# Graph block: turned probabilities spread by four transfers, later products with them, two alternating PSUM banks

## What was changed

VectorE now turns the probabilities in 32x32 blocks, in two instructions of eight heads each, into a new buffer `flip`, reading every fourth column. Four transfers of 256 KB per slot then spread 32 partitions each over all 128 partitions of `probT`, seen as `by_block`. TensorE's transposes and ScalarE's copies of `probT` are gone from the slots; the last two graphs keep them. Of the normalisation VectorE keeps the upper eight heads, ScalarE does the lower eight. The products with the probabilities move from the end of the slot to after the k projection of the next slot, for graph t-2. The banks `ps_a` and `ps_b` swap roles from slot to slot. The queue of SyncE is unrolled and not a loop any more.

```diff
+        flip = sb("flip", [P, QUADS, HEADS, BLK])            # QUADS 4, BLK 32, HALF 8
+        by_block = probT[:, :, :].rearrange("p h n -> p (h n)").rearrange("p (i h n) -> p i h n", i=QUADS, h=HEADS)
 # SyncE, slot t, b = t - 1
+                    wait(sp, flipped, 2 * b + 2)
+                    wait(sp, pv_done, b)
+                    for q in range(QUADS):
+                        sp.dma_start(by_block[:, q, :, :], flip[BLK * q:BLK * q + BLK, :, :, :]).then_inc(exchanged, 16)
                     wait(sp, residual_added, b)
...
-            run_slots(sp, slot, -4)
+            run_slots_unrolled(slot, -4)
 # TensorE, slot t
+                ps_x, ps_y = (ps_a, ps_b) if u % 2 == 0 else (ps_b, ps_a)
                 def scores():
-                    wait(pe, probT_copied, C * (t - 1))
-                def turn(c):
-                    for h in range(HPC):
-                        last = pe.transpose(ps_heads[c][:, h * P:(h + 1) * P],
-                                            prob[:, pv_mod(u, -1, 2), HPC * c + h, :], ident[:, :])
                 def times_v(c):
-                    b = t - 1
+                    b = t - 2
+                        wait(pe, exchanged, 16 * QUADS * (b + 1))
-                                  v[:, pv_mod(u, -1, 4), col:col + HD], probT[:, HPC * c + h, :], True, True)
+                                  v[:, pv_mod(u, -2, 4), col:col + HD], by_block[:, :, HPC * c + h, :], True, True)
-                project("q", u, ps_a)         # waited for squared, t - 4
+                project("q", u, ps_x)         # waits for residual_added, t - 2
-                project("k", u, ps_b)         # waited for residual_added, t - 2
+                project("k", u, ps_y)         # waits for squared, t - 4
+                for c in range(C):
+                    times_v(c)
                 v of graph t + 2 into ps_x
-                turn(0) ... turn(3)
                 adj_times_x1()
                 project_out()                 # into ps_y
                 expert_product()              # into ps_x
                 route()
-                all_times_v()
 # ScalarE, slot t
-                round_oT(t - 2)
                 exps(t - 1, pv_mod(u, -1, 2), HEADS // 2, HEADS)
-                copy_projected(0, u, ps_a)
-                copy_projected(1, u, ps_b)
+                copy_projected(0, u, ps_x)
+                normalise_lower()             # 8 x activation Copy 128x128, scale=inv_sum, after zero_rows_out
+                copy_projected(1, u, ps_y)
+                round_oT(t - 2)
                 copy of v
-                for c in range(C):
-                    copy_turned(c)
 # VectorE, slot t
-                oT_lo of graph t - 2
                 bias of graph t
                 wait(dve, exp_done, b + 1)    # b = t - 1
+                wait(dve, flipped, 2 * b)
                 inv_sum
-                    dve.tensor_tensor(prob[:, p2, :, :], ...).then_inc(normalised, 1)
+                    dve.tensor_tensor(prob[:, p2, HALF:HEADS, :], ...).then_inc(upper_normalised, 1)
+                    def flip_half(heads):
+                        dve.transpose(flip[:, :, heads, :].rearrange("p j h n -> p h j n"),
+                                      prob[:, p2, heads, :].rearrange("p h (m j) -> p h j m", j=QUADS)
+                                      ).then_inc(flipped, 1)
+                    wait(dve, exchanged, 16 * QUADS * b)
+                    wait(dve, upper_normalised, b + 1)
+                    flip_half(slice(HALF, HEADS))
+                    wait(dve, lower_normalised, b + 1)
+                    flip_half(slice(0, HALF))
+                oT_lo of graph t - 2
                 maxima of graph t, and the rest as before
```

More of the change, by code:

```diff
@@ L107, in graph_block_program @@
         picked = sb("picked", [P, 2, P])
+        QUADS = 4
+        BLK = P // QUADS
+        flip = sb("flip", [P, QUADS, HEADS, BLK])
+        HALF = HEADS // 2
+        by_block = probT[:, :, :].rearrange("p h n -> p (h n)").rearrange("p (i h n) -> p i h n", i=QUADS, h=HEADS)
         RING = 10
@@ L199, in graph_block_program @@
         normalised = sem("normalised")
+        upper_normalised = sem("upper_normalised")
+        lower_normalised = sem("lower_normalised")
+        flipped = sem("flipped")
+        exchanged = sem("exchanged")
         last_inverted = sem("last_inverted")
@@ L416, in tail @@
                 load_x(L)
-                sp.wait_ge(turned, C * B)
+                sp.wait_ge(turned, 2 * C)
                 load_place(3)
@@ L580, in project @@
                         [(xT_hi[:, nxt, j, :], xT_lo[:, nxt, j, :]) for j in range(C)]).then_inc(qk_done, 1)
-                def turn(c):
-                    b = t - 1
[L584 to L590, removed]
-                    for h in range(HPC):
-                        last = pe.transpose(ps_heads[c][:, h * P:(h + 1) * P],
-                                            prob[:, pv_mod(u, -1, 2), HPC * c + h, :], ident[:, :])
-                    last.then_inc(turned, 1)
                 def times_v(c):
-                    b = t - 1
+                    b = t - 2
                     if not live(b):
@@ L602, in times_v @@
                         wait(pe, y_split, b - 1)
-                    wait(pe, probT_copied, C * b + c + 1)
+                        wait(pe, exchanged, 16 * QUADS * (b + 1))
                     for h in range(HPC):
@@ L615, in slot @@
                 if quad_live:
+                    if live(t - 3):
+                        wait(pe, residual_added, t - 2)
+                    else:
+                        wait(pe, qk_copied, copied)
+                project("q", u, ps_x)
+                if quad_live:
                     if live(t - 5):
@@ L619, in slot @@
                         wait(pe, v_copied, t + 2)
-                        wait(pe, qk_copied, copied - 1)
-                project("q", u, ps_a)
[L622 to L626, removed]
-                project("k", u, ps_b)
+                project("k", u, ps_y)
+                for c in range(C):
+                    times_v(c)
                 b = t + 2
@@ L634, in slot @@
                     else:
-                        wait(pe, squared, t - 4)
+                        wait(pe, residual_added, t - 2)
                     if isinstance(t, int) and t == -2:
                         pe.wait_ge(w_split, 3)
-                    mm3(ps_a[:, :],
+                    mm3(ps_x[:, :],
                         [(xT_hi[:, xpar, j, at:at + P], xT_lo[:, xpar, j, at:at + P])
@@ L641, in slot @@
                         [(w_hi["v"][:, j, :], w_lo["v"][:, j, :]) for j in range(C)]).then_inc(v_done, 1)
[L642 to L645, removed]
                 def adj_times_x1():
@@ L672, in project_out @@
                         else:
-                            wait(pe, residual_added, b)
-                        mm3(ps_b[:, :], [(oT_hi[:, j, :], oT_lo[:, j, :]) for j in range(C)],
+                            wait(pe, squared, t - 4)
+                        mm3(ps_y[:, :], [(oT_hi[:, j, :], oT_lo[:, j, :]) for j in range(C)],
                             [(w_hi["o"][:, j, :], w_lo["o"][:, j, :]) for j in range(C)]).then_inc(proj_done, 1)
@@ L682, in expert_product @@
                         else:
-                            wait(pe, squared, b)
+                            wait(pe, residual_added, t - 2)
                         wait(pe, ld_hi, (b + 1) * 16)
                         for c in range(C):
-                            mm(ps_a[:, :], yT_hi[:, y2, c, :], expert_hi[:, c, :], c == 0, False)
-                            mm(ps_a[:, :], yT_lo[:, y2, c, :], expert_hi[:, c, :], False, False)
+                            mm(ps_x[:, :], yT_hi[:, y2, c, :], expert_hi[:, c, :], c == 0, False)
+                            mm(ps_x[:, :], yT_lo[:, y2, c, :], expert_hi[:, c, :], False, False)
                         wait(pe, ld_lo, (b + 1) * 16)
                         for c in range(C):
-                            last = mm(ps_a[:, :], yT_hi[:, y2, c, :], expert_lo[:, c, :], False, c == C - 1)
+                            last = mm(ps_x[:, :], yT_hi[:, y2, c, :], expert_lo[:, c, :], False, c == C - 1)
                         last.then_inc(conv_done, 1)
@@ L700, in route @@
                         mm(ps_small[0:1, P + 2:P + 2 + E], ones[:, :], shares_sum[:, :], True, True).then_inc(router_done, 1)
-                def all_times_v():
-                    for c in range(C):
-                        times_v(c)
                 adj_times_x1()
@@ L714, in scores @@
                 pe.wait_ge(biased, HPC * b)
-                pe.wait_ge(probT_copied, C * (b - 1))
                 for c in range(C):
@@ L724, in turn @@
                 if b < L:
-                    pe.wait_ge(normalised, b + 1)
+                    pe.wait_ge(normalised, 1)
                     pe.wait_ge(biased, HPC * (b + 2))
@@ L728, in turn @@
                     pe.wait_ge(last_normalised, c + 1)
```

(71 more changed lines are left out.)

## What the kernel has to compute

```python
a = jnp.einsum('bhnd,bhmd->bhnm', q, k) * scale + bias      # bias = adj + adj
row_nonzero = jnp.any(a != 0, axis=-1, keepdims=True)
p = jax.nn.softmax(jnp.where(row_nonzero, a, -jnp.inf), axis=-1)
p = jnp.where(jnp.isnan(p), 0.0, p)
o = jnp.einsum('bhnm,bhmd->bhnd', p, v)
x = _layernorm(x + o.transpose(0, 2, 1, 3).reshape(B, N, D) @ Wo.T)
...
top1 = jnp.argmax(x.mean(axis=1) @ router_w + router_b, axis=-1)
out = jnp.einsum('bnm,bmk->bnk', adj, jnp.einsum('bnh,bhk->bnk', x, expert_w[top1]))
y = relu(batch norm of out over the graphs of one expert)
x = _layernorm(x + y)
```

## Where the time went without the edit

| what | before |
|---|---|
| median of three runs | 2696.92 us (2695.84 to 2697.48) |
| span of the profiled execution, beside the slowest of the timed runs | 2697.5 us, 2697.48 us |
| busy: PE, PEld, DVE, ACT, POOL | 95%, 79%, 78%, 66%, 33% |
| chain that ended last: PE | 88% (L541 79%, L592 8%) |
| from 1000 to 1200 us, of 200 us: PE, DVE, ACT busy | 200.00, 157.64, 129.13 us |
| DMA busy there | 49%, 180 GB/s |

### One profiled run, no edit

How to read it: one execution, slowest core, us unless ns; L and a number is a source line. 1 busy time by engine, 2 the same in 40 slices (tenths; PEclk the granted TensorE clock), 3 DMA queues, 4 the chain that set the end, 5 groups by cost and what they waited for, 6 DMA issues and landing times.

```text
span 2697.5 us, 61313 instructions
## 1 busy us (share of the span) xinstructions
PE 2570.3 (95%) x20258; PEld 2137.7 (79%) x20258; DVE 2101.4 (78%) x4083; ACT 1782.9 (66%) x6186; POOL 891.0 (33%) x527
## 2 busy tenths in 40 slices
PE   7899999999999999999999999999999999977665
PEld 6788888888888888888888888888888888865554
DVE  5977878777787787877877778777787787875887
ACT  4666666666666666666666666666666666665988
POOL 2133333223233233322323333323232233122877
PEclk9999999999999999999999999999999999988888
DMA  5545545445454454444545445445454454587997
GB/s 218 191 163 184 179 165 191 165 174 188 163 192 166 180 186 168 180 172 167 196 163 183 169 179 194 164 174 181 165 189 166 181 191 155 195 317 309 413 420 286
DMA packets 154767, 538.26 MB, mean 200 GB/s; under 512 B 17554, under 2 KB 50322, under 8 KB 107666
## 3 DMA queue, kind: packets, MB, share of 16 engines
q1 hardware_dynamic: 154514, 534.87, 53.3%
HBM read 425.75 MB, written 109.05 MB: 198 GB/s over the span
## 4 chain that ended last, share of the span: by engine, by line
PE 88%; DVE 3%; ACT 3%; ACTq 2%; issue 2%; POOL 0%; DMA 0%; SPq 0%; DVEq 0%; POOLq 0%
PE bank L541 79%; PE bank L592 8%; ACT bnT L1523 2%; ACTq L1507 2%; ACTq L1523 1%; PE bank L1419 1%; DVE prob L1049 1%; PE bank L1458 0%; DVE prob L1032 0%; DVE x_in L1588 0%; DVE table_area L1604 0%; ACT prob L873 0%; DMA prob<-wqT 0%; DVE abs_max L1060 0%; DVE neg_max L1055 0%
## 5 line engine op out<-in xcount | busy, mean ns | idle before, releaser
L873 ACT ACTIVATE prob<-prob,neg_max 128x128 f32<-128x128 f32 x2024 | 783.1, 395 | 7.8 <-DVE abs_max L1060 7.8
L497 POOL TENSOR_TENSOR norm<-norm,constants 128x1 f32<-128x1 f32 x125 | 68.5, 548 | 1402.0 <-DVE norm L1104 1402.0
L873 ACT ACTIVATION_READ_ACCUMULATOR prob<-prob,neg_max 128x1 f32 x2024 | 392.7, 194 | 0.0
L487 POOL TENSOR_TENSOR moments<-moments,conv 128x1024 f32 x122 | 296.2, 2428 | 233.7 <-ACT conv L920 208.1
L859 ACT ACTIVATE qk<-bank 128x512 f32<-128x512 f32 x256 | 152.6, 597 | 319.5 <-PE bank L541 319.5
L1032 DVE SCALAR_TENSOR_TENSOR prob<-bank,adj_in 128x512 f32<-128x512 f32 x508 | 314.4, 682 | 10.2 <-PE bank L541 10.2
L1049 DVE TENSOR_TENSOR prob<-prob,inv_sum 128x2048 f32<-128x2048 f32 x126 | 291.0, 2309 | 4.3
L1055 DVE TENSOR_REDUCE neg_max<-prob 128x16 f32<-128x2048 f32 x127 | 289.4, 2279 | 0.0
L1060 DVE TENSOR_REDUCE abs_max<-prob 128x16 f32<-128x2048 f32 x127 | 289.3, 2278 | 0.0
L473 POOL TENSOR_TENSOR xT_lo<-xT_in,xT_hi 128x1024 fp32r<-128x1024 f32 x62 | 274.8, 4432 | 5.0
L866 ACT ACTIVATE probT<-bank 128x512 f32<-128x512 f32 x504 | 260.3, 612 | 12.1 <-PE bank L592 12.1
(11 more groups left out here) (179 smaller groups left out, 5912.4 us busy)
## 6 DMA issues: line engine op xcount, KB each, us to landing
expert_hi<-expert_hi_scratch SPq DMA_DIRECT2D x123, 1024.0 KB, 4.8
expert_lo<-expert_lo_scratch SPq DMA_DIRECT2D x123, 1024.0 KB, 6.9
x_in<-x SPq DMA_DIRECT2D x128, 256.0 KB, 2.6
x_scratch<-x SPq DMA_DIRECT2D x128, 256.0 KB, 2.4
conv_in<-conv_scratch SPq DMA_DIRECT2D x32, 1024.0 KB, 11.9
x_in<-x_scratch SPq DMA_DIRECT2D x32, 1024.0 KB, 10.3
out<-x_in SPq DMA_DIRECT2D x32, 1024.0 KB, 13.6
xT_in<-xT SPq DMA_DIRECT2D x63, 512.0 KB, 3.5
```

Source lines behind the costliest of these rows:

```text
L487: pool.tensor_tensor(acc, acc, conv[:, :, :].rearrange("p k d -> p (k d)"), ALU.add).then_inc(moments_added, 1)
L873: last = act.activation(prob[:, par2, h, :], prob[:, par2, h, :], ACT.Exp, bias=neg_max2[:, par2, h:h + 1], scale=2.0, accum_out=row_sum[: ...
```

## On the chip

Run time went up by 4.0%.

The changed kernel takes 2803.85 us (median of four runs, 2803.35 to 2805.7), the kernel before 2696.38 us (median of four). The ratio is 1.0402, with a 95% interval of 1.0388 to 1.0417: 107 us slower, where 172 us less had been forecast.

What follows compares the result with a forecast made beforehand. TensorE bounds the steady slots at 18.68 us; afterwards VectorE, about 17.1 us, becomes the bound, with 17.3 us per slot taken. About 124 slots times 1.4 us save 172 us, giving 2525 us, between 2485 and 2620 us.

Steps and rivals of the forecast that it cites:

- TensorE's gain: Steady slots on TensorE: taking out sixteen transposes saves 1.74 us, so its slot falls from 18.68 to an estimated 16.94 us.
- 17.3 us per slot: Steady slot of the whole kernel: three nearly equal loops of about 17 us, with small waits between them, give 17.3 us.
- VectorE becomes the bound: Steady slots: VectorE's slot, about 17.1 us, becomes the bound at about the time that TensorE needs.
- The price of a turn: VectorE's two added block turns of 1024 elements each: at the rate of the normalisation the two cost 2.3 us.
- the 17.1 us of the sum: VectorE's slot: 15.9 us of work and short latencies, net addition 1.15 us, new semaphore steps; about 17.1 us.
- the halved normalisation: VectorE's slot: the change halves the normalisation of 2.29 us.
- the prediction's sum: VectorE's slot: 15.9 us plus two turns at 2.3 us less half the normalisation, about 17.1 us with semaphore steps.
- strongest way to the other side: VectorE's turns, reading every fourth element, at half the normalisation's rate: 4.6 us, slot 19.4 us, kernel about 2785 us; no separate chance.
- slower: Whole kernel: slower by over 0.2%, chance 0.13.
- the sum had counted a gain in every slot: Whole kernel: about 124 slots times 1.4 us is 172 us gained, giving 2525 us.
- The transfers in the steady part: The four transfers per slot: they have nearly a slot to land, and DMA is half idle.

## Afterwards

### Why the prediction was wrong

- **TensorE's gain: most of it was there to be had.** The prediction took 1.74 us of transposes out of a slot of 18.68 us, which left 16.94 us for TensorE, and it assumed 17.3 us per slot for all engines together. With one of VectorE's two turns left out and its loop unrolled, TensorE was busy for 200 of 200 us and the mean slot was 17.30 us. So TensorE itself needs about 0.36 us more than was estimated for it.

- **VectorE becomes the bound: right.** In the changed kernel TensorE waits 172.9 us between 200 and 2200 us for `oT_lo`, which VectorE makes after its turns, while VectorE's own longest total is 68.5 us.

- **The price of a turn: this is the step that failed, and the main cause.** The prediction let the two turns run at the rate of the normalisation and put 2.3 us on them. They took 3.87 us. That is 1.57 of the 1.84 us by which VectorE's slot of 18.94 us exceeds the 17.1 us of the sum; most of the rest is the halved normalisation, which takes 1.33 us up to the next instruction and not 1.15. What makes the turns slow is that they read every fourth 32-bit column: reading 32 columns in a row, a turn fell from 2005 to 1239 ns and the kernel from 2803.85 to 2617.18 us, 80 us faster than the kernel before. Put into the prediction's sum, 3.87 us gives a slot of about 18.6 us, level with the 18.68 us before, so the turns took the whole forecast gain; the next two points are what made the kernel slower than before. The prediction named the slow turn as its strongest way to the other side, at half the rate and 2785 us, and gave all of "slower" a chance of only 0.13. That 2785 us lies near the measured 2803.85 us is in part luck: the turns took 3.87 us and not the 4.6 us of that sum, and the stops of VectorE's loop, which it did not have, made up for it. No row ahead of the change had a read with such a step, so no measurement stood behind the choice between the two prices.
- **The return of VectorE's loop: not in the prediction.** The change made VectorE the engine on which all else waits, and it lengthened the body of its loop (30 recorded instructions per slot, 28 before). Every eight slots VectorE stood still for 3.5 to 4.1 us, against 0.49 us between rounds before the change, when it also had idle time to cover it. Unrolling VectorE's queue took the stops away and 71 us off (2732.95 us, ratio to the kernel before 1.0134); the mean slot was then 18.78 us. Putting SyncE's queue back into a loop left the stops (3.93 us, 2814.13 us); a loop of four slots on VectorE shortened them to 0.61 us (2763.71 us) and halved the packets of one instruction queue from 121 to 62 (51 before the change). So the length of the body is what costs; where between the two lengths the stops begin was not measured. The Trainium skill, page "Runtime: NRT & Kernel Launch", section "Instruction fetch mechanics", has a taken branch whose target is out of the loaded window wait for a load of the target. The runs with a long and a short body agree.

- **The ends of the stage: not in the sum.** The start up to the sixth slot, the last two slots and all behind them take 28 us more in the changed kernel than before. With one turn left out and VectorE unrolled the slots came out at the forecast (a mean of 17.30 us against 17.3), but the time was 2555.28 us, 30 us above 2525, and the ends account for it: they took 19 us more than before, where the sum had counted a gain in every slot. VectorE's longest single wait behind the steady part, 14.28 us, is at the end of the stage, where the probabilities are issued behind the loads of expert weights; the prediction said that the transfers had nearly a slot to land, which holds for the middle alone. What lengthens the first slots was not taken apart.

- **The transfers in the steady part: right.** The products with the probabilities start right behind the k projection, at a DMA share of 0.72, and with all transfers in place the kernel ran in 2555.28 us with one turn left out and VectorE's loop unrolled.

The two costs of VectorE are not alike in weight. The stepped read is worth 187 us and decides the sign: without it the kernel is faster than before even with the stops (2617.18 us). The stops and the longer slots of the loop are worth 71 us; without them alone the kernel is still 1.3% slower.

### What to carry to other kernels

When work moves from the bound engine to the one with the second largest load, that engine's time per round decides the result, and the new instruction has to be priced with its access pattern: a step of 16 bytes between 32-bit reads cost 0.77 us on 1.24 here. If the order of the elements can be paid for where the data is moved anyway, or at the writing end, let the engine that is full read in a row; whether a stepped write is cheaper for the earlier instruction was not tried here. An engine that becomes the bound also lays its loop's return open, so look at the gap at the end of a round and at the length of the body, and unroll it (71 us here) or halve it (40 us).

### What the runs showed of the hardware

- A turn in blocks of 32x32 on VectorE, 128x1024 of 32-bit elements, takes 1239 ns read in a row and 2005 ns read at every fourth element; both write with the same stepped pattern of runs of 32.
- The return of a loop on VectorE costs 0.61 us with a body of four slots and 3.5 to 4.1 us with eight slots of the changed kernel. With eight slots of the kernel before, which have fewer instructions, VectorE stood still for 0.49 us there, and the view puts that down to a wait for ScalarE.
- With the stops in it, the granted clock of TensorE from 1000 to 1200 us is 0.98; with VectorE unrolled it is 1.00. After a stop, in which TensorE waits 4.84 us, the granted clock from 1136 to 1138.3 us is 0.50, the lower of its two levels (1.2 GHz), and its eight adjacency matmuls take 2.06 us and not 1.13:

```profile
1136.28 2.06 PE L555 MATMUL bank<-adjT_in,x 128*128 128x129 f32 x8 [4.84 <-DVE oT_lo L1066]
```

- A transfer of 256 KB between two buffers on the chip lands in 4.7 us (median of 504), but the four that were issued after six loads of 1 MB in the same queue took 14.9 to 18.2 us. The row gives the least, the median and the most:

```profile
DMA to landing us min/median/max: 3.5/4.7/18.2
```
